# Attention and feed-forward layer: statistics and scalings reordered in the opening, scale set-up moved into group 1

## The diff under test

On VectorE, the statistics of chunk 3 stand ahead of the maxima of chunk 0; those of chunk 4 stay behind the maxima of chunk 1. The statistics of chunk 5 start only after the first rows of maxima. ScalarE and GpSimd take the root and the scaling of chunk 3 ahead of the stacking of chunk 2, and the copy of the high part of v (`high_v`) is a step of its own. The copy of turned keys signals `ks_copied` by itself; the copy of turned queries keeps `stk_copied`. TensorE's order in phase a follows. The set-up of the weights' scales moves from the end of phase a into group 1, that of the shift into group 2, and the steps that use them to later units. ScalarE's early exponentials are moved some places among its other steps, and GpSimd's `low_v` steps likewise.

```diff
-SHIFT_RESIDUAL_AT = {(1, 5): 0, (2, 5): 1, (3, 5): 2}
+SHIFT_RESIDUAL_AT = {(2, 5): 0, (2, 13): 1, (3, 5): 2}
-TOPS_ROW_AT, BOUNDS_AT = (0, 14), (0, 15)
+TOPS_AT, SCALES_ROW_AT, TOPS_ROW_AT, BOUNDS_AT = ((1, 3), (1, 5), (1, 6)), (1, 13), (1, 14), (1, 15)
+SHIFT_AT = (2, 1)
-WP_SCALED_AT, WP_HIGH_AT, WP_LOW_AT = (1, 10), (1, 13), (2, 10)
+WP_SCALED_AT, WP_HIGH_AT, WP_LOW_AT = (2, 9), (2, 12), (3, 2)
-SCALE_BANK, TOPS_BANK, SCALE_COL = 0, 6, C
+SCALE_BANK, TOPS_BANK, SCALE_COL = 6, 6, C
...
# TensorE
             def set_up_scales():
                 pe.wait_ge(tau_ready, 1)
-                pe.wait_ge(qkv_scaled, NCH - 1)
+                pe.wait_ge(half_kept, 2)
+                pe.wait_ge(rows_copied, 5)
...
# TensorE
             def first_max_tile(c, t):
-                pe.wait_ge(stk_copied, c + 1)
+                if c == 0:
+                    pe.wait_ge(stk_copied, 1)
+                pe.wait_ge(ks_copied, c + 1)
...
                     elif s % 2 == 0:
                         pe.wait_ge(half_kept, g)
-                        pe.wait_ge(set_up, 1)
+                        if s == 4:
+                            pe.wait_ge(set_up, 1)
...
# TensorE, phase a
                 qkv_products(2)
+                qkv_products(3)
                 first_maxima(0, 0, 2)
                 turn_stacks(1)
                 first_maxima(0, 2, 2)
-                qkv_products(3)
                 first_maxima(1, 0, 2)
-                turn_stacks(2)
                 first_maxima(1, 2, 2)
                 qkv_products(4)
+                turn_stacks(2)
                 first_maxima(2, 0, 2)
                 turn_stacks(3)
                 first_maxima(2, 2, 2)
-                first_maxima(3, 0, TPC)
+                first_maxima(3, 0, 2)
                 qkv_products(5)
-
+                first_maxima(3, 2, 2)
+                qkv_products(6)
+
+                max_rows(0)
                 turn_stacks(4)
-                qkv_products(6)
-                max_rows(0)
                 early_scores(0)
...
# ScalarE
             stack_k(1)
             stack_q(1)
             scale_qkv(2)
             copy_stacks(1)
+            scale_qkv(3)
+            high_v(2)
             stack_k(2)
             stack_q(2)
+            copy_stacks(2)
+            stack_k(3)
+            stack_q(3)
+            high_v(3)
+            copy_stacks(3)
+            scale_qkv(4)
+            high_v(4)
             stack_k(4)
             copy_stacks(4)
             early_exponentials(0)
...
# VectorE
             stats(2)
+            stats(3)
             maxima(0)
-            stats(3)
             maxima(1)
             stats(4)
             maxima(2)
             maxima(3)
             max_parts(0)
-            sums(5)
+            set_up_root()
             max_rows(0)
-            moments(5)
-            input_variance(5)
-            attention_variance(5)
-            set_up_root()
+            stats(5)
             stats(6)
             stats(7)
-            maxima(4)
-            maxima(5)
-            set_up_scales()
-            maxima(6)
-            set_up_tops()
-            maxima(7)
+            for c in range(EARLY_CHUNKS, NCH):
+                maxima(c)
...
# GpSimd
             rstd_a(2)
+            rstd_a(3)
+            bias_qk(2)
+            split_qk(2)
+            low_v(1)
+            bias_qk(3)
+            split_qk(3)
+            low_v(2)
+            rstd_a(4)
+            low_v(3)
             bias_qk(4)
             split_qk(4)
```

More of the change, by code:

```diff
@@ L380, in build @@
         stk_turned = sem("stk_turned")
+        ks_copied = sem("ks_copied")
         stk_copied = sem("stk_copied")
@@ L511, in set_up_tops @@
                 pe.wait_ge(tops_ready, 1)
-                pe.wait_ge(half_kept, 1)
-                pe.wait_ge(rows_copied, 3)
                 mm(ps[:, TOPS_BANK, 0:4], ones[0:4, :], diag_top, start=True, stop=True).then_inc(set_pe, 1)
@@ L531, in turn_stacks @@
                 if j >= 1:
-                    pe.wait_ge(stk_copied, j)
+                    pe.wait_ge(ks_copied, j)
+                    pe.wait_ge(stk_copied, min(j, NG))
                 bk = bank16(2, BF16)
@@ L591, in scores @@
                 pe.wait_ge(rows_copied, 2 + n // HALF)
-                if n == 0:
-                    pe.wait_ge(tops_ready, 1)
                 if n >= 2:
@@ L649, in next_max @@
                         max_tile(*tiles.pop(0))
+                if (g, i) == SCALES_ROW_AT:
+                    set_up_scales()
                 if (g, i) == TOPS_ROW_AT:
@@ L809, in phase_a @@
                 first_maxima(2, 2, 2)
-                first_maxima(3, 0, TPC)
+                first_maxima(3, 0, 2)
                 qkv_products(5)
-                turn_stacks(4)
+                first_maxima(3, 2, 2)
                 qkv_products(6)
                 max_rows(0)
+                turn_stacks(4)
                 early_scores(0)
@@ L819, in phase_a @@
                 early_values(1)
-                first_maxima(4, 0, 2)
                 early_values(2)
                 early_values(3)
+                first_maxima(4, 0, 2)
+                early_values(4)
+                qkv_products(7)
+                early_values(5)
                 turn_stacks(5)
-                qkv_products(7)
-                early_values(4)
+                early_values(6)
                 first_maxima(4, 2, 2)
-                early_values(5)
+                early_values(7)
                 first_maxima(5, 0, 2)
-                early_values(6)
+                early_values(8)
+                turn_stacks(6)
                 first_maxima(5, 2, 2)
-                early_values(7)
-                turn_stacks(6)
-                early_values(8)
+                early_values(9)
                 first_maxima(6, 0, 2)
-                early_values(9)
+                early_values(10)
                 turn_stacks(7)
-                set_up_scales()
                 first_maxima(6, 2, 2)
-                early_values(10)
+                early_values(11)
                 first_maxima(7, 0, 2)
-                early_values(11)
                 early_values(12)
@@ L895, in scale_qkv, with high_v @@
                 last.then_inc(qkv_scaled, 1)
+            def high_v(j):
+                s = value_slot(j)
                 act.wait_ge(qkv_scaled, j + 1)
@@ L946, in copy_stacks @@
                 src = bank16(2, BF16)
-                last = act.activation(ks[0:NROW, ds(j * CH, CH)], src[0:NROW, 0:CH], ACT.Copy)
+                act.activation(ks[0:NROW, ds(j * CH, CH)], src[0:NROW, 0:CH], ACT.Copy).then_inc(ks_copied, 1)
                 if j < NG:
-                    last = act.activation(qs[0:NSTK, ds(j * CH, CH)], src[0:NSTK, CH:2 * CH], ACT.Copy)
-                last.then_inc(stk_copied, 1)
+                    act.activation(qs[0:NSTK, ds(j * CH, CH)], src[0:NSTK, CH:2 * CH], ACT.Copy).then_inc(stk_copied, 1)
                 if j == 0:
@@ L1039, in _ @@
             scale_qkv(0)
[L1040 to L1047, removed]
+            high_v(0)
+            stack_k(0)
+            stack_q(0)
+            scale_qkv(1)
+            high_v(1)
+            copy_stacks(0)
+            stack_k(1)
+            stack_q(1)
+            scale_qkv(2)
+            copy_stacks(1)
+            scale_qkv(3)
+            high_v(2)
+            stack_k(2)
+            stack_q(2)
+            copy_stacks(2)
[5 more added lines that the diff above has]
+            high_v(4)
             stack_k(4)
@@ L1052, in _ @@
             early_exponentials(2)
+            early_exponentials(3)
+            early_exponentials(4)
             scale_qkv(5)
-            early_exponentials(3)
+            high_v(5)
+            early_exponentials(5)
+            early_exponentials(6)
             stack_k(5)
-            early_exponentials(4)
+            early_exponentials(7)
             copy_stacks(5)
-            early_exponentials(5)
             scale_qkv(6)
-            early_exponentials(6)
+            early_exponentials(8)
             scale_qkv(7)
-            early_exponentials(7)
+            early_exponentials(9)
             stack_k(6)
-            early_exponentials(8)
             copy_stacks(6)
+            early_exponentials(10)
+            high_v(6)
             stack_k(7)
-            early_exponentials(9)
+            early_exponentials(11)
             copy_stacks(7)
-            early_exponentials(10)
+            high_v(7)
+            early_exponentials(12)
             skip_tile(0, 0)
-            early_exponentials(11)
+            early_exponentials(13)
             skip_tile(0, 1)
-            early_exponentials(12)
+            early_exponentials(14)
             skip_tile(0, 2)
-            early_exponentials(13)
+            early_exponentials(15)
             skip_tile(0, 3)
-            early_exponentials(14)
-            early_exponentials(15)
             skip_high(0)
@@ L1144, in set_up_root, with set_up_weight_top, set_up_other_tops @@
```

(32 more changed lines are left out.)

## The program it belongs to

```
xn    = LN_c(x)                                   # over 384 channels
a     = LN(xn[:, :96]); qkv = BN1(w_qkv @ a)      # q, k: 16 rows each, v: 96
out   = softmax(q.T k / 4) v                      # 4096 positions per image
y     = BN2(w_proj @ relu(cat(out, xn[:, 96:])))
x     = x + y
t     = tokens(x)
t     = t + gelu(LN(t) @ kron(c_fc_1, c_fc_2).T) @ kron(c_proj_1, c_proj_2).T
```

## Baseline

| | |
|---|---|
| Time, median of 3 runs | 273.89 us (273.58 to 274.1) |
| Profiled execution | 273.73 us, span 271.9 us on the slowest core |
| TensorE (PE) busy | 234.8 us, 86% |
| VectorE (DVE) busy | 204.6 us, 75% |
| ScalarE (ACT) busy | 189.8 us, 70% |
| GpSimd (POOL) busy | 167.7 us, 62% |
| Chain that ended last | PE 66%, issue 8%, POOL 8%, DVE 7%, ACT 7%, DMA 2% |

### Its profile

One profiled execution on the slowest core, in us unless ns is written; L12 is line 12 of the kernel. 1 busy time (PEld: TensorE's weight loads), 2 busy tenths in 40 slices (PEclk: granted clock), 3 DMA queues, 4 the chain that ended last, 5 costly groups with the idle time before them and its releaser, 6 DMA issues.

```text
span 271.9 us, 5919 instructions; the slowest of 8 cores (268.9 to 271.9 us)
## 1 busy us (share of the span) xinstructions
PE 234.8 (86%) x2238; PEld 162.8 (60%) x2238; DVE 204.6 (75%) x543; ACT 189.8 (70%) x298; POOL 167.7 (62%) x140
## 2 busy tenths in 40 slices
PE   0156879899979999999999999997999998996884
PEld 0155546687845677677776787785788544442132
DVE  0795898958898978878888787872558997999133
ACT  2039473567869788989899898969964666757550
POOL 0047558656059879997989879896785010575600
PEclk9999999999999999999999999999999999999799
DMA  3999999000000000430003300024006000012243
GB/s 55 280 277 284 287 183 169 12 0 2 0 0 2 2 0 5 67 54 0 2 2 56 62 2 0 4 44 76 2 2 114 6 0 0 4 41 75 76 147 127
DMA packets 13820, 17.13 MB, mean 63 GB/s; under 512 B 3456, under 2 KB 12928, under 8 KB 13792
## 3 DMA queue, kind: packets, MB, share of 16 engines
q1 hardware_dynamic: 11392, 13.54, 20.0%
q0 software_dynamic: 2112, 3.15, 7.2%
q10 hardware_dynamic: 288, 0.07, 0.1%
HBM read 10.46 MB, written 3.15 MB: 50 GB/s over the span
## 4 chain that ended last, share of the span: by engine, by line
PE 66%; issue 8%; POOL 8%; DVE 7%; ACT 7%; DMA 2%; ACTq 0%; POOLq 0%; DVEq 0%
PE ps L600 9%; PE ps L547 7%; PE ps L707 7%; PE ps L633 5%; PE ps L635 5%; PE ps L637 5%; PE ps L630 5%; PE ps L584 5%; PE ps L732 3%; PE ps L741 3%; DMA ident<-in_ident 2%; PE ps L556 2%; PE ps L757 2%; PE ps L521 2%; ACT vq L893 2%
## 5 line engine op out<-in xcount | busy, mean ns | idle before, releaser
L1598 POOL TENSOR_TENSOR pool<-pool 128x1024 f16<-128x1024 f32 x46 | 99.8, 2196 | 17.4 <-ACT pool L968 17.2
L1257 DVE TENSOR_REDUCE mxp<-ps 128x1 f32<-128x512 f32 x96 | 64.4, 689 | 11.6 <-PE ps L547 9.9
L968 ACT ACTIVATE pool<-ps 128x1024 f32<-128x1024 f32 x56 | 56.9, 1032 | 1.3 <-PE ps L600 1.3
L964 ACT ACTIVATE pool<-ps 128x1024 f16<-128x1024 f32 x46 | 47.4, 1030 | 13.0 <-PE ps L600 12.9
L633 PE MATMUL ps<-vs,pool 128*128 128x97 f16 x368 | 52.8, 206 | 0.4 <-DVEq L1186 0.4
L635 PE MATMUL ps<-vs,pool 128*128 128x96 f16 x368 | 52.7, 207 | 0.0
L637 PE MATMUL ps<-vs,pool 128*128 128x97 f16 x368 | 52.6, 205 | 0.0
L1006 ACT ACTIVATE pool<-ps,gelu_scale 128x512 f32<-128x512 f32 x48 | 31.0, 691 | 19.7 <-PE ps L732 19.6
L635 PEld LDWEIGHTS ps<-vs,pool 128*128 128x128 f16 x368 | 35.8, 97 | 6.8
L633 PEld LDWEIGHTS ps<-vs,pool 128*128 128x128 f16 x368 | 35.5, 97 | 5.8 <-issue 0.9
L547 PE MATMUL ps<-ks,qs 96*128 96x512 bf16 x96 | 36.5, 382 | 0.5 <-DVE mxp L1257 0.4
(11 more groups left out here) (179 smaller groups left out, 462.6 us busy)
## 6 DMA issues: line engine op xcount, KB each, us to landing
xtok<-in_xtok SPq DMA_DIRECT2D x7, 768.0 KB, 14.2
xtok<-shift_row POOLq DMA_DIRECT2D x4, 768.0 KB, 6.7
out<-xtok SPq DMA_DIRECT2D x3, 768.0 KB, 3.6
wide<-in_x SPq DMA_DIRECT2D x8, 192.0 KB, 13.0
xtok<-in_xtok SPq DMA_DIRECT2D x4, 192.0 KB, 6.9
out<-xtok SPq DMA_DIRECT2D x4, 192.0 KB, 2.0
wp_raw<-in_w_proj_t SPq DMA_DIRECT2D x1, 576.0 KB, 8.2
fc_raw<-in_fc_t SPq DMA_DIRECT2D x3, 192.0 KB, 10.2
```

The costliest lines, as they stand in the source:

```text
L964: act.activation(p_hi[:, i % RING, :].rearrange("p (h n) -> p h n", h=KPU), scores, ACT.Exp, scale=SCALE).then_inc(high_act, 1)
L968: act.activation(p32[:, i % RING, :].rearrange("p (h n) -> p h n", h=KPU), scores, ACT.Exp, scale=SCALE).then_inc(exp_done, 1)
L1257: v.tensor_reduce(mxp[:, t, c:c + 1], ps[:, MAX_BANKS[n % 2], :], AX.X, ALU.max).then_inc(mx_free, 1)
L1598: g.tensor_tensor(p_lo[:, i % RING, :], p32[:, i % RING, :], p_hi[:, i % RING, :], ALU.subtract).then_inc(low_pool, 1)
```

## Expected

Ahead of the first scores no engine is full, a chain bounds the start; after that TensorE bounds the kernel. The terms 1.5 + 1.7 + 0.8 - 0.4 = 3.6 us gave 270.3 us, range 268.3 to 272.4.

## On the chip

The edit cost 9.5% of the run time.

| | before | after |
|---|---|---|
| Time, median | 273.87 us (273.58 to 274.1) | 299.76 us (299.1 to 300.38) |
| Profiled execution, span | 273.73 us, 271.9 us | 299.46 us, 297.6 us |
| TensorE busy | 234.8 us | 247.9 us |
| VectorE busy | 204.6 us | 214.2 us |
| ScalarE busy | 189.8 us | 190.1 us |

The ratio is 1.0945, with an interval of 1.0922 to 1.0969: 25.9 us slower.

The account below looks back on a forecast made before the run.

Parts of the forecast that it names:

- the moved set-up: Groups 1 and 2: the returning scale set-up and shift are mostly hidden on VectorE (42.09 of 50 us busy), costing 0.4 us.
- The way to the other side: Early gain swallowed by new waits; set-up in groups 1 and 2 delays maxima, holds accumulator bank: 275.5 us; slower 0.08.
- The gains of the opening: Ahead of group 1: three credits, 1.5, 1.7 and 0.8 us, from earlier statistics, rows before the turn, and set-up moved out.
- The earlier statistics of chunk 3: Opening chain: statistics, root and scaling of chunk 3 run early, half of a 3.00 us delay credited, 1.5 us.
- a product block of 1.71 us: Opening: a product block of about 1.8 us now stands between the maxima of chunk 3, a reason for crediting only half.
- The rows set ahead of the turn: Opening, TensorE: turn of chunk 4 and sums of chunk 5 go behind the rows, saving 1.7 of 2.2 us.
- The set-up moved out of the last maxima: End of opening: scale set-up and shift leave VectorE's stream where the last maxima are awaited, gaining 0.8 us.

## Afterwards

### Why the prediction was wrong

- **Forecast 270.3 us, a gain of 3.6 us; measured 299.76 us, a loss of 25.9 us.** The step that failed is the one on the moved set-up: that it would return in groups 1 and 2, where VectorE was busy 42.09 of 50 us, be mostly hidden there, and cost 0.4 us. It cost some 26 us: the old opening with the late set-up alone took 299.59 us, the new opening with the set-up at its old place 276.2 us.

- **The main cause is VectorE's set-up steps waiting for GpSimd.** At the end of the opening GpSimd has gaps: before, it was idle from 66.2 to 75.8 us, and a 128x3 product and a 4x4 diagonal there took VectorE 0.16 and 0.22 us. In groups 1 to 3 it subtracts for some 2.13 us in nearly every unit. Steps of VectorE that read two tensors from SBUF, or scale one from SBUF to SBUF, and met a subtraction waited until it was over: the same product took 1.90 us, the diagonal 1.88 us. Six such steps took 16.49 us, and 5.98 us when GpSimd subtracted only 128 of 1024 columns; the kernel then took 278.97 us, 20.8 us less. In the changed kernel's trace neither TensorE nor ScalarE waits for a subtraction, so this gain comes by way of VectorE. The steps on the projection's weights stood in groups 1 and 2 before as well, but in gaps of GpSimd: the one at 123.97 us, at the start of a gap of 1.66 us, took 1.67 us, and 3.14 us after the change. The free time of an engine said nothing here: the steps would have fitted into VectorE's 8 us per 50, but not at the moments at which they stood.

- **A row that the prediction used shows the wait.** It took the first step of the shift at 1.69 us, at 76.89 us. The next step, of the same size, took 0.56 us; GpSimd's subtraction ran from 75.79 to 78.16 us, and the longer step ended at 78.58 us. In the changed kernel, where it started ahead of a subtraction, it took 0.55 us.

- The Trainium skill, "SBUF — State Buffer", section "Who interferes with whom", says that VectorE's operations with two SBUF inputs, and those in a mode that uses two ports, share a way to SBUF with GpSimd, that the one that comes second "fully blocks", and that `tensor_reduce` never contends. The trace agrees: the product and the diagonal end with GpSimd's subtraction to within 0.02 us, a reduction beside one took its own 1.34 us, and with a step that reads PSUM in the diagonal's place (0.34 us, beside a subtraction too) the wait was gone.

- **Why a wait of 2 us on VectorE stops TensorE.** The maxima stand behind the set-up steps in VectorE's stream, and two banks hold TensorE's tiles for them: the 128x3 product makes a stop of 1.88 us. The chain product, diagonal, product makes one of 2.88 us. The weights' steps make those of 2.59 and 4.61 us by way of ScalarE, whose exponentials free TensorE's tiles and stand behind waits of 1.82 us for the scaled weights and 6.83 us for the scale of the folded weights. Of the last stop 1.86 us were there before; the other 2.75 us are just as much as the step on the fc weights grew, from 1.81 to 4.56 us, though the change had not moved that step. TensorE had 1 us to spare in 50.

- **Stops are paid again by the clock.** In the changed kernel seven slices of 10 us between 110 and 220 us show a granted clock of 0.68 to 0.88, at most 13.6 us of work at full clock; before, all show 1.00. Products put into the four longest stops kept the clock at 1.00 up to 190 us, and the kernel took 291.58 us, 8.2 us less, with more work on TensorE. How much of this is the clock alone isn't shown, since other waits moved as well. The Trainium skill, "TensorE: Matmul & The Clock Gate", section "What's actually happening", says that the lower clock is the default and that activity releases it; the run with the filled stops, at 1.00 up to 190 us, agrees.

- **The way to the other side was named, but not its size.** The prediction had set-up delaying the maxima and holding the accumulator bank until TensorE stops, at 275.5 us, with 0.08 for slower. The delay is right. The bank is not: the stop at the start of group 2 is 0.42 us, and before there was one of 0.43 us at the start of group 1. The waits for GpSimd and the lower clock were not in the sum.

- **The gains of the opening came, but smaller and not from where they were forecast.** 4.0 us were forecast ahead of group 1; the rows of maxima run 2.56 us ahead in unit 12 of group 0 and 2.99 us in unit 4 of group 1. The earlier statistics of chunk 3, credited with 1.5 us, gave some 0.2 us: the maxima for the first rows were ready at 45.54 us for 45.11 us, in a profile that starts 0.67 us later. In the chain after, the last of them stand behind a product block of 1.71 us, which the prediction had named and counted too low. The rows set ahead of the turn, credited with 1.7 us, gave 2.1 us. The set-up moved out of the last maxima, credited with 0.8 us, gave 0.9 us between the first rows and the second. But these terms don't add up one by one: with the new order and the set-up left in place, the second rows came at 76.55 us for 76.44 us, so the order alone gains nothing.

### What to carry to other kernels

An engine's idle share says how much work fits, not where: before a step is moved into a stretch, look at what the engine beside it does at that moment, and at whether the step shares a way to memory with it. Work that needs VectorE with two SBUF inputs belongs where GpSimd is idle, or gets an input from PSUM, and steps next to it must be freed as well. Where one engine is full, a stop may cost twice: its own length, and the slices at a lower clock behind it.

### What the runs showed of the hardware that was not expected

- The same stop may or may not cost the clock. In one execution of the changed kernel, two cores stop for 2.59 us at the same scores; core 0 goes on at the full rate, core 5 at half of it. TensorE's timeline of core 0, then of core 5:

```profile
167.89 0.59 PE L602 MATMUL ps<-qs,ks 99*128 99x512 bf16 x2 [2.59 <-ACT pool L976]
```
```profile
174.02 1.01 PE L602 MATMUL ps<-qs,ks 99*128 99x512 bf16 x2 [2.59 <-ACT pool L976]
```

  The spans of the eight cores, which run one program, spread from 290.3 to 297.6 us in it.

- The recorded starts, some tenths of a microsecond apart, don't tell which of the two engines waits. Before, VectorE's step on the fc weights starts 0.38 us ahead of GpSimd's subtraction (180.59 and 180.97 us): it takes 1.81 us, and the subtraction 3.42 us. After, it starts 0.30 us ahead (199.62 and 199.92 us), takes 4.56 us, and the subtraction 2.63 us. That step was not moved by the change.
